# Up projection of the routed experts with the weights stationary and the token rows moving

## The diff under test

The up projection now takes the weights as the stationary operand (128 hidden units at a time) and the transposed rows (128) as the moving one, so that its result has the hidden units on the partitions, as the down projection needs them. The hidden transposes and VectorE's copies of them go. There are 11 groups of 128 units: five of silu units, one that holds the last 64 silu units and the last 64 linear units, five of linear units; the host orders the columns of the weights so. The tail of the down projection is padded with zeros from 64 to 128 rows. The loops of the stage are unrolled on all engines over the 71 tiles, and the gathered rows have four buffers in place of two.

```diff
-        self.tail = ctx.enter_context(nc.sbuf_tensor("wd_tail", [HTAIL, 2, D], BF16))
+        self.tail = ctx.enter_context(nc.sbuf_tensor("wd_tail", [P, 2, D], BF16))
...
-        g = pair("g", [P, D], BF16)
+        NG = 4
+        g = [sb(f"g{p}", [P, D], BF16) for p in range(NG)]
...
-        up_ps = ctx.enter_context(nc.psum_tensor("up_ps", [P, 4, 512], F32))
+        silu_ps = ctx.enter_context(nc.psum_tensor("silu_ps", [P, 2, 4, P], F32))
+        lin_ps = ctx.enter_context(nc.psum_tensor("lin_ps", [P, 2, 4, P], F32))
...
             @block.scalar
...
+                    if t < ET:
+                        eng.wait_ge(p_silu, t + 1)
+                        if t >= 1:
+                            eng.wait_ge(v_h, 3 * t)
+                        eng.activation(sil[:, 0:4, :], silu_ps[:, 0], ACT.Silu).then_inc(a_sil, 1)
+                        eng.activation(sil[:, 4, :], silu_ps[:, 1, 0], ACT.Silu)
+                        eng.activation(sil[0:HTAIL, FULL, :], silu_ps[0:HTAIL, 1, 1], ACT.Silu).then_inc(a_sil, 1)
...
             @block.vector
...
-                        eng.tensor_copy(ht[t.par][:, 0:HC - 1, :], ht_ps[:, 0:HC - 1, :]).then_inc(v_ht.sem, 1)
-                        eng.tensor_copy(ht[t.par][0:HTAIL, HC - 1, :], ht_ps[0:HTAIL, HC - 1, :]).then_inc(v_ht.sem, 1)
...
+                        h = ht[t % 2]
+                        eng.tensor_tensor(h[:, 0:4, :], sil[:, 0:4, :], lin_ps[:, 0], ALU.mult).then_inc(v_h, 1)
+                        eng.wait_ge(a_sil, 2 * t + 2)
+                        eng.tensor_tensor(h[0:HTAIL, FULL, :], sil[0:HTAIL, FULL, :], silu_ps[HTAIL:P, 1, 1],
+                                          ALU.mult).then_inc(v_h, 1)
+                        eng.wait_ge(p_up, t + 1)
+                        eng.tensor_tensor(h[:, 4, :], sil[:, 4, :], lin_ps[:, 1, 0], ALU.mult).then_inc(v_h, 1)
...
             @block.tensor
...
-                        for c in range(DC):
-                            for i in range(4):
-                                ins = eng.matmul(up_ps[:, i, 0:HALF], gt[t.par][:, c, :],
-                                                 wu[:, buf, c, i * HALF:(i + 1) * HALF], start=c == 0,
-                                                 stop=c == DC - 1)
-                        ins.then_inc(p_up.sem, 1)
...
+                def units(to, j, t, buf):
+                    for c in range(DC):
+                        ins = eng.matmul(to, wu[:, buf, c, j * P:(j + 1) * P], gt[t % 2][:, c, :],
+                                         start=c == 0, stop=c == DC - 1)
+                    return ins
...
+                        for j in range(HC):
+                            ins = units(silu_ps[:, j // 4, j % 4], j, t, buf)
+                        ins.then_inc(p_silu, 1)
+                        for j in range(4):
+                            ins = units(lin_ps[:, 0, j], HC + j, t, buf)
+                        ins.then_inc(p_lin, 1)
+                        units(lin_ps[:, 1, 0], HC + 4, t, buf).then_inc(p_up, 1)
...
-                        for c in range(HC):
-                            k = P if c < HC - 1 else HTAIL
-                            ins = eng.transpose(ht_ps[0:k, c, :], h[t.par][:, c * P:c * P + k], ident_b[:])
-                        ins.then_inc(p_ht.sem, 1)
...
-    up = np.concatenate([L0_ffn_w1, L0_ffn_w3], axis=1)
+    cut = HID - HTAIL
+    up = np.concatenate([L0_ffn_w1, L0_ffn_w3[:, cut:], L0_ffn_w3[:, :cut]], axis=1)
```

More of the change, by code:

```diff
@@ L214, in load_down @@
                       self.w2[e][0:(HC - 1) * P, :].rearrange("(c p) n -> p c n", p=P)).then_inc(done, 16)
-        eng.dma_start(self.tail[:, e % 2, :], self.w2[e][(HC - 1) * P:HID, :]).then_inc(done, 16)
+        eng.dma_start(self.tail[0:HTAIL, e % 2, :], self.w2[e][(HC - 1) * P:HID, :]).then_inc(done, 16)
     def landed(self, e):
@@ L1054, in pair, with sem @@
             return [sb(f"{name}{p}", shape, dt) for p in (0, 1)]
-        def count(name, **kw):
-            return Count(sems, nc, name, **kw)
+        def sem(name):
+            return sems.enter_context(nc.semaphore(name))
         ident_b = kept["ident_b"]
@@ L1061, in routed @@
         table = sb("table", [1, 2, ET], I32)
-        g = pair("g", [P, D], BF16)
+        NG = 4
+        g = [sb(f"g{p}", [P, D], BF16) for p in range(NG)]
         gt = pair("gt", [P, DC, P], BF16)
-        sil = sb("sil", [P, HID], F32)
-        h = pair("h", [P, HID], BF16)
+        FULL = HC - 1
+        sil = sb("sil", [P, HC, P], F32)
         ht = pair("ht", [P, HC, P], BF16)
         y = pair("y", [P, D], BF16)
-        up_ps = ctx.enter_context(nc.psum_tensor("up_ps", [P, 4, 512], F32))
+        silu_ps = ctx.enter_context(nc.psum_tensor("silu_ps", [P, 2, 4, P], F32))
+        lin_ps = ctx.enter_context(nc.psum_tensor("lin_ps", [P, 2, 4, P], F32))
         down_ps = ctx.enter_context(nc.psum_tensor("down_ps", [P, D], F32))
         gt_ps = ctx.enter_context(nc.psum_tensor("gt_ps", [P, DC, P], BF16))
-        ht_ps = ctx.enter_context(nc.psum_tensor("ht_ps", [P, DC, P], BF16))
         steps = plan(nc, sems, ctx, kept, down_ps[:, 0:E], table, rows_d)
[L1074 to L1085, removed]
+        g_w = sem("g_w")
+        d_g = [sem(f"d_g{p}") for p in range(NG)]
+        d_y = [sem(f"d_y{p}") for p in (0, 1)]
+        p_gt, p_silu, p_lin, p_up, p_dn = (sem(n) for n in ("p_gt", "p_silu", "p_lin", "p_up", "p_dn"))
+        a_gt, a_sil, a_y = (sem(n) for n in ("a_gt", "a_sil", "a_y"))
+        v_h, v_y, v_zero = (sem(n) for n in ("v_h", "v_y", "v_zero"))
         with nc.Block() as block:
@@ L1090, in _ @@
                 steps["pool"](eng)
-                eng.wait_ge(p_gt.sem, p_gt.at(1))
+                eng.wait_ge(p_gt, 1)
                 weights.load_up(eng, 1)
@@ L1096, in _ @@
                     if e >= 2:
[L1098 to L1102, removed]
+                        last = eng.value_load(kept["ends"][0:1, e - 2:e - 1], min_val=1, max_val=ET)
+                        eng.wait_ge(p_up, last)
+                        settled(eng, kept["spare"])
+                        weights.load_up(eng, e)
+                        eng.wait_ge(p_dn, last)
+                        settled(eng, kept["spare"])
+                        weights.load_down(eng, e)
                     for part in (weights.d_up, weights.d_down):
@@ L1108, in _ @@
             def _(eng):
-                for s in (d_g, ahead.d_raw, ahead.d_xt):
-                    s.prime(eng)
+                ahead.d_raw.prime(eng)
+                ahead.d_xt.prime(eng)
                 steps["sync"](eng)
                 steps["planned"](eng)
[L1114 to L1135, removed]
+                def load(t):
+                    if t >= NG:
+                        eng.wait_ge(p_gt, t - NG + 1)
+                    settled(eng, kept["spare"])
+                    row = eng.value_load(table[0:1, 0, t:t + 1], min_val=0, max_val=GROWS - P)
+                    eng.dma_start(g[t % NG][:], rows_d[bass.ds(row, P), :]).then_inc(d_g[t % NG], 16)
@@ new lines, in _ @@
+                for t in range(3):
+                    load(t)
+                for t in range(ET + 1):
+                    if t + 3 < ET:
+                        load(t + 3)
+                    if t >= 1:
+                        u = t - 1
+                        eng.wait_ge(a_y, u + 1)
+                        eng.wait_ge(v_y, u + 1)
+                        eng.dma_start(y_d[u * P:(u + 1) * P, :], y[u % 2][:]).then_inc(d_y[u % 2], 16)
+                    if 6 <= t < 6 + DC:
+                        ahead.load(eng, Tile((t - 6) // 2, t % 2))
@@ L1137, in _ @@
+                for n in (0, 1):
+                    ahead.load_rows(eng, Tile(0, n))
+                    ahead.load(eng, Tile(DC // 2, n))
+                for u in (ET - 2, ET - 1):
+                    eng.wait_ge(d_y[u % 2], 16 * (u // 2 + 1))
             @block.scalar
             def _(eng):
[L1139 to L1161, removed]
@@ L1163, in _ @@
-                pipeline(eng, {"gt": (1, 0, ET), "up": (0, 0, ET), "y": (-1, 0, ET), "wh": (-8, 0, DC)}, step)
+                ahead.a_hi.prime(eng)
+                eng.wait_ge(p_gt, 1)
+                eng.copy(gt[0][:], gt_ps[:]).then_inc(a_gt, 1)
+                for t in range(ET + 1):
+                    if t + 1 < ET:
+                        eng.wait_ge(p_gt, t + 2)
+                        if t >= 1:
+                            eng.wait_ge(p_up, t)
+                        eng.copy(gt[(t + 1) % 2][:], gt_ps[:]).then_inc(a_gt, 1)
+                    if t < ET:
+                        eng.wait_ge(p_silu, t + 1)
+                        if t >= 1:
+                            eng.wait_ge(v_h, 3 * t)
+                        eng.activation(sil[:, 0:4, :], silu_ps[:, 0], ACT.Silu).then_inc(a_sil, 1)
+                        eng.activation(sil[:, 4, :], silu_ps[:, 1, 0], ACT.Silu)
+                        eng.activation(sil[0:HTAIL, FULL, :], silu_ps[0:HTAIL, 1, 1], ACT.Silu).then_inc(a_sil, 1)
```

(108 more changed lines are left out.)

## The computation

```python
def _grouped_swiglu(xr, w1, w2, w3, group_sizes):
    xb = xr.astype(jnp.bfloat16)
    w1t, w3t, w2t = (jnp.swapaxes(w, 1, 2).astype(jnp.bfloat16) for w in (w1, w3, w2))
    h = jax.nn.silu(jax.lax.ragged_dot(xb, w1t, group_sizes))
    h = h * jax.lax.ragged_dot(xb, w3t, group_sizes)
    return jax.lax.ragged_dot(h, w2t, group_sizes).astype(xr.dtype)
...
routed_in = xt[tok_idx] * scores_sorted[:, None]
routed_out = _grouped_swiglu(routed_in, w1, w2, w3, num_tokens_per_expert)
shared = jax.nn.silu(xt @ sw1.T) * (xt @ sw3.T) @ sw2.T
out = shared.at[tok_idx].add(routed_out)
```

## The kernel as it stood

| | before |
|---|---|
| time, median of 3 | 2160.55 us (2154.31 to 2160.74) |
| profiled execution, its time | 2162.36 us |
| profiled execution, its span | 2160.6 us |
| granted TensorE clock, mean | 0.962 |
| TensorE busy | 2012.9 us (93%) |
| VectorE / ScalarE / GpSimd busy | 837.8 / 554.0 / 237.3 us |
| chain that ended last: up_ps L1221 / down_ps L1237 / gt_ps L1210 / ht_ps L1246 | 15% / 8% / 2% / 2% |
| chain: shared expert, sup_ps L1425 / sdown_ps L1448 | 22% / 12% |

### Profiler output for the unedited kernel

How to read it: one execution, slowest core, us unless ns; L and a number is a source line. 1 busy time by engine, 2 the same in 40 slices (tenths; PEclk the granted TensorE clock), 3 DMA queues, 4 the chain that set the end, 5 groups by cost and what they waited for, 6 DMA issues and landing times.

```text
span 2160.6 us, 39024 instructions
## 1 busy us (share of the span) xinstructions
PE 2012.9 (93%) x11665; PEld 1597.9 (74%) x11736; DVE 837.8 (39%) x1990; ACT 554.0 (26%) x830; POOL 237.3 (11%) x363
## 2 busy tenths in 40 slices
PE   7689999999993899999999789799999999999998
PEld 6478888888783455555555455799999999999996
DVE  3357777776555134222222222223322232223322
ACT  4534444443222234222222222211001110101000
POOL 0112222222221000000000000000100001000100
PEclk9889999999896899999999999899999999999998
DMA  7234444444733533551156731422232223222221
GB/s 267 66 107 148 160 153 171 168 153 151 217 136 137 135 113 117 140 141 58 58 138 143 171 88 48 147 78 78 84 109 79 78 78 108 87 78 78 93 82 59
DMA packets 94928, 253.66 MB, mean 117 GB/s; under 512 B 10784, under 2 KB 27168, under 8 KB 91808
## 3 DMA queue, kind: packets, MB, share of 16 engines
q1 hardware_dynamic: 76448, 184.88, 25.2%
q0 software_dynamic: 18432, 68.17, 12.5%
HBM read 193.76 MB, written 93.85 MB: 133 GB/s over the span
## 4 chain that ended last, share of the span: by engine, by line
PE 61%; DMA 4%; issue 1%; DVE 1%; SPq 0%; ACT 0%; POOL 0%; POOLq 0%; ACTq 0%; DVEq 0%
PE sup_ps L1425 22%; PE up_ps L1221 15%; PE sdown_ps L1448 12%; PE down_ps L1237 8%; DMA we<-in_w 2%; PE gt_ps L1210 2%; PE ht_ps L1246 2%; PE st_ps L1457 1%; DMA wd_tail<-in_w 1%; DMA sraw<-in_sw 0%; DMA sxt_f<-xt_d 0%; SPq L1035 0%; DVE wd_l L270 0%; SPq L1036 0%; POOL we L209 0%
## 5 line engine op out<-in xcount | busy, mean ns | idle before, releaser
L1221 PE MATMUL up_ps<-we,gt 128*128 x2272 | 354.1, 315 | 19.1 <-POOLq L1105 19.1
L1221 PEld LDWEIGHTS up_ps<-we,gt 128*128 128x128 bf16 x2272 | 220.6, 98 | 131.2 <-issue 19.9
L1425 PE MATMUL sup_ps<-wu_h,xt_h 128*128 128x352 f32 x1024 | 211.0, 328 | 7.4 <-DVE xt_l L1378 7.4
L1183 DVE TENSOR_TENSOR h<-sil,up_ps 128x352 bf16<-128x352 f32 x142 | 67.6, 517 | 372.3 <-ACT sil L1153 372.3
L1425 PE MATMUL sup_ps<-wu_l,xt_h 128*128 128x352 f32 x1024 | 208.0, 325 | 0.0
L1425 PE MATMUL sup_ps<-wu_h,xt_l 128*128 128x352 f32 x1024 | 207.7, 325 | 0.0
L1425 PEld LDWEIGHTS sup_ps<-wu_h,xt_h 128*128 128x128 f32 x1024 | 171.3, 190 | 7.9 <-DVE xt_l L1378 7.9
L1425 PEld LDWEIGHTS sup_ps<-wu_l,xt_h 128*128 128x128 f32 x1024 | 172.6, 190 | 0.0
L1425 PEld LDWEIGHTS sup_ps<-wu_h,xt_l 128*128 128x128 f32 x1024 | 172.3, 190 | 0.0
L858 PE MATMUL o_ps<-att_h,xnt_h 128*128 (+1 forms) x512 | 172.1, 418 | 0.0
L1237 PE MATMUL down_ps<-we,ht 128*128 x640 | 149.7, 379 | 17.5 <-issue 15.8
(11 more groups left out here) (168 smaller groups left out, 2733.9 us busy)
## 6 DMA issues: line engine op xcount, KB each, us to landing
we<-in_w POOLq DMA_DIRECT2D x16, 1408.0 KB, 13.4
g<-rows_d SPq DMA_DIRECT2D x71, 256.0 KB, 2.7
y_d<-y SPq DMA_DIRECT2D x71, 256.0 KB, 2.0
xs<-in_x SPq DMA_DIRECT2D x32, 512.0 KB, 6.2
xr<-in_x SPq DMA_DIRECT2D x32, 512.0 KB, 5.7
x_d<-x SPq DMA_DIRECT2D x32, 512.0 KB, 2.7
xt_d<-x2t SPq DMA_DIRECT2D x32, 512.0 KB, 3.9
sxt_f<-xt_d SPq DMA_DIRECT2D x32, 512.0 KB, 6.3
```

What stands on the lines that cost most here:

```text
L1183: eng.tensor_tensor(h[t.par][:, i * HALF:(i + 1) * HALF], sil[:, i * HALF:(i + 1) * HALF], up_ps[:, 2 + i, 0:HALF], ALU.mult).then_inc(v_h ...
L1221: ins = eng.matmul(up_ps[:, i, 0:HALF], gt[t.par][:, c, :], wu[:, buf, c, i * HALF:(i + 1) * HALF], start=c == 0, stop=c == DC - 1)
L1425: ins = eng.matmul(up_ps[:, i, 0:HALF], x[t.par][:, c, :], w[:, c, i * HALF:(i + 1) * HALF], start=c == 0 and x is xt_h and w is wu_h, sto ...
```

## Forecast, written ahead of the run

TensorE was taken to bound the routed stage: 0.56 us a tile saved on hidden transposes less 0.12 on the up projection gives 0.44, or 31 us over 71 tiles, so 2160.5 falls to about 2130 us, range 2108 to 2255.

## Measured

New time over old: 1.1814, so slower.

The changed kernel takes 2553.02 us, median of 4 (2545.88 to 2554.69), against 2160.64 us before: ratio 1.1814, interval 1.1786 to 1.1843, so 392 us or 18% slower.

The account below looks back on a forecast made before the run.

Parts of the forecast that it names:

- the pace of the up projection: Routed stage, up projection: 88 matmuls at the gathered transposes' 57.5 ns each, 5.06 us a tile against 4.94 before.
- one gap: TensorE's gap ahead of the down projection: shrinking worth at most 14 us, none of it counted.
- The thin margin: Up projection: breaks even at 62.5 ns a matmul, against the 57.5 ns assumed.
- the way to end slower: Up projection: burst pace fails over 88 matmuls with register-picked buffer, falling towards 98 ns; chance about one in four.
- the case: Slower case for the up projection: at 80 ns a matmul the stage loses 109 us, about 2270 us in all.
- The wait for expert weights: Routed stage: one long wait of 17.2 us, caused by the loads, stays or eats a little of the gain.
- The gap ahead of the down projection: TensorE in the routed stage: may shrink, worth at most 0.2 us a tile, 14 us; none taken.

## Afterwards

### Why the prediction was wrong

The kernel was forecast at 2130 us, 31 us faster, and became 392 us slower.

**Main cause.** In the changed kernel each of the 88 matmuls of a tile's up projection waits for an address that TensorE's sequencer (the part that steps through its program) makes from the register that holds the weight buffer, about 128 ns each, while the matmul itself needs 56. With the 88 different addresses cut to 8, registers and number of matmuls unchanged, the kernel took 2080.61 us in place of 2552.98; with 48 it took 2187.43. These three load the weights of two experts only, which by itself changes nothing (2552.98 against 2553.02 us).

**The step that failed** is the pace of the up projection: "eight gathered transposes, each with its load, start the next group after 0.46 us, 57.5 ns each. 88 of them are 5.06 us". As a pace of the array this is right, and it holds over 88 matmuls: with the weight buffer fixed in the program (and the loads of experts 2 to 7 left out) they ran 56 ns apart, 4.91 us for 88, and the kernel took 2079.87 us. But the transposes have fixed addresses, and the matmuls that the step was applied to don't. They took 11.24 us, 128 ns each. Per tile that is 6.2 us more than forecast, in 71 tiles some 440 us. The period of a tile went from 8.75 to 14.53 us. Taken over all tiles of the two traces, the up projection with the gap behind it takes 6.4 us a tile more than before (about 450 us), the hidden transposes are gone (39 us), and a wait for expert weights of 17.2 us and some 0.1 us a tile at the tail of the down projection fall away; together that is the 393 us, within a few us.

The forecast did see that the stage "now has to issue and fetch nearly twice the instructions", but used it only as a reason to expect no gain at one gap, and put no price on it.

**Why the kernel before didn't show it.** It made 44 such addresses a tile: 32 for matmuls of 352 columns, whose starts are 149 ns apart (4.77 us for 32), and 12 for matmuls of 512 columns, 216 ns apart. An estimate with the price of 128 ns, which was measured on weight loads while these addresses are of the moving operand: each was ready before the array wanted it, 32 x 128 = 4.1 us against 4.77, and the cost lay hidden with 20 ns to spare a matmul. The change keeps the columns (11,264 a tile) and cuts them into pieces of 128, so the array could take one address in 56 ns.

**The thin margin and the way to end slower.** It was right that the up projection had to stay under 62.5 ns a matmul, and that the register-picked buffer might break it. The mechanism was wrong: I priced it by the weight load, 98 ns at worst, and took 80 ns for the case, 2270 us. The weight load was never the limit (96 ns long in the changed kernel and 98 ns with the buffer fixed, and overlapping the matmuls). The trace before bounded the cost of a matmul with a register-made address only from above, by the 149 ns of those with 352 columns; nothing in it said that it was under 98. The range ended at 2255 us, below even that case, and 298 us short of the result.

**What else was said.** The hidden transposes did go, 0.56 us a tile, as forecast. The unrolling brings nothing by itself: the kernel before with the stage unrolled took 2158.81 us, 0.9991 of before (0.9975 to 1.0007). The four gather buffers were not run by themselves. The wait for expert weights, said to stay, all but went: the up projection's waits on them fell from 19.1 us in all to 2.0, in tiles so much longer that the loads have time; that hid 17 us of the loss. The gap ahead of the down projection didn't shrink. As drawn it grew from 0.22 to about 0.45 us; with the missing record of the first down matmul allowed for, from about 0.15 to 0.4. The trace puts it down to VectorE's last product, yet the value that the down projection needs was made a tile earlier, and the gap is gone with 8 addresses or a fixed buffer though all waits on VectorE are the same. This points to the sequencer arriving late here too.

**The other side of the sum.** With the fixed buffer the period was 7.95 us, 0.80 less than before: 0.56 from the hidden transposes, about 0.2 from the gap, 0.2 from a down projection that hands over after 2.37 us in place of 2.57, less 0.14 for the up projection (4.91 against 4.77 us, where the forecast had 5.06 against the drawn 4.94). The forecast had 0.44. The gain in the down projection was nobody's plan. Half of it is seen at the two matmuls of the tail, which has 64 rows before and is padded to 128 in the changed kernel; before, they hand over after 0.54 us:

```profile
1009.51 0.60 PE L1237 MATMUL down_ps<-wd_tail,ht 64*128 x2
1010.05 0.63 PE L1246 MATMUL ht_ps<-ident_b,h 128*128 128x128 bf16 x6
```

After, it is 0.43 us (896.08 to 896.51). With the kernel before unrolled it is still 0.54, so the unrolling isn't the cause; the padding alone was not run.

So the plan of the change is sound for the array, worth 57 us in 71 tiles, and lost to how the buffer is addressed. The other 24 us by which 2079.87 us lies under the kernel before are largely the expert weights that this run doesn't wait for. Whether a kernel that keeps all of its computation and loads can have the 57 us (by a branch on the buffer with fixed addresses in each arm, say) was not run.

### What to carry to other kernels

Before cutting matmuls of many columns into more matmuls of few, count what TensorE's sequencer does for each: an address made from a register cost 128 ns here, so by this price it hides behind 352 columns (149 ns) and doesn't behind 128 (56 ns). A pace read from a burst with fixed addresses, such as transposes, can't be used for matmuls that pick their buffer at run time. Count different addresses, not matmuls: here 8 addresses, each made once, served 88 matmuls. The compiled program shows them without a run, as instructions between the matmuls; a matmul row of the trace before with such an address bounds their price from above.

### What the runs showed of the hardware that was not expected

- A matmul and weight load whose address sits ready in a register runs as fast as one with a fixed address: 48 silu matmuls hand over after 2.68 us in either run, and the period is 7.95 us in both.
- Starved in this way, TensorE looked 94% busy on the page, and the granted clock was still 1.00 over almost all of the stage. After the first tiles it fell in 8 places, for a few us each: windows of the changed kernel (length, then busy of TensorE, its weight loads, VectorE, ScalarE and GpSimd with counts, granted clock, DMA share, GB/s) show

```profile
1020.00:1025.00 5.00, 4.43 (x35) 3.35 (x36) 1.27 (x3) 0.19 (x2) 0.00 (x0) 0.99 0.01 3
1025.00:1029.00 4.00, 3.95 (x11) 1.47 (x11) 0.00 (x0) 0.00 (x0) 0.00 (x0) 0.59 0.00 0
1029.00:1034.00 5.00, 5.00 (x57) 4.13 (x55) 0.69 (x1) 1.50 (x2) 0.00 (x0) 1.00 0.33 105
```

  a mean of 0.59 between 1025 and 1029 us, mostly the 1.2 GHz level. TensorE had done matmuls about 128 ns apart before it, as in the other tiles, where the clock didn't fall; what sets this tile apart stays open. The down projection's first nine matmuls took 3.71 us there in place of 2.10. Little was lost: the next tile's 48 silu matmuls took 4.56 us (1029.48 to 1034.04) in place of 5.9, as they would if the sequencer had gone on issuing meanwhile.
